# Self-attention of a one-layer perceiver kernel: element-wise work shared by GpSimd and VectorE is given to VectorE alone, two additions on GpSimd are moved

## The edit

GpSimd loses the `qk` products, the three adds that made the head sums of the last key, the probabilities of queries 2 and 3, and the weighted values and pair sums of query 3. VectorE makes them, with one more reduction for the last key's head sums; the two scratch tiles fall away. Each pair sum follows its own weighted values directly. On GpSimd `x1b` now waits for all products, and `x2b` for the last part of the three-way split.

```diff
             for t in range(S):
                 pool.wait_ge(s["var_eps_done"], 2 + t)
                 g.tensor_tensor(rstd[1][:, t:t + 1], ...)
-            for t in range(1, S):
-                pool.wait_ge(s["qkv_done"], t + 1)
-                g.tensor_tensor(qk[:, 0:t, t], qkv[:, 0:t, 0], qkv[:, t:t + 1, 1].to_broadcast([128, t, D]), ALU.mult)
-            pool.wait_ge(s["qk_pool"], S - 1)
-            by_head = qk[:, 0:S - 1, S - 1].rearrange("p q (h d) -> p q h d", d=HD)
-            g.tensor_tensor(head4[:], by_head[:, :, :, 0:4], by_head[:, :, :, 4:8], ALU.add)
-            g.tensor_tensor(head2[:], head4[:, :, :, 0:2], head4[:, :, :, 2:4], ALU.add)
-            g.tensor_tensor(sc0[:, 0:S - 1, S - 1], head2[:, :, :, 0], head2[:, :, :, 1], ALU.add)
+            pool.wait_ge(s["x1_done"], S)
+            pool.wait_ge(s["qk_done"], 2 * S - 1)
             g.tensor_tensor(x1b[:], x1[:], row_sb[:, 1, :]..., ALU.add).then_inc(s["x1b_done"], 1)
-            t = S - 1
-            q = slice(2, 4)
-            pool.wait_ge(s["expr_done"], 2)
-            g.tensor_tensor(pn[:, q], expd[:, q], expr[:, q]..., ALU.mult)
-            g.tensor_tensor(pv[:, t]..., pn[:, t]..., qkv[:, :, 2]..., ALU.mult)
-            g.tensor_tensor(pv2[:, t], pv[:, t, 0:2], pv[:, t, 2:4], ALU.add)
             for t in range(S):
                 pool.wait_ge(s["var_eps_done"], 2 + S + t)
                 g.tensor_tensor(rstd[2][:, t:t + 1], ...)
+            pool.wait_ge(s["xn3_lo"], S)
             g.tensor_tensor(x2b[:], x2[:], row_sb[:, 2, :]..., ALU.add).then_inc(s["x2b_done"], 1)
...
             def products(t):
                 dve.wait_ge(s["qkv_done"], t + 1)
+                if t:
+                    v.tensor_tensor(qk[:, 0:t, t], qkv[:, 0:t, 0], qkv[:, t:t + 1, 1].to_broadcast([128, t, D]), ALU.mult)
                 v.tensor_tensor(qk[:, t, 0:t + 1], ...)
             def head_sums(t):
...
-                if 0 < t < S - 1:
-                    dve.wait_ge(s["qk_pool"], t)
+                if t:
                     v.tensor_reduce(sc0[:, 0:t, t], qk[:, 0:t, t]..., AX.X, ALU.add)
...
-            probabilities(0, slice(0, 2))
+            halves(probabilities)
...
             weigh_values(0, 0, 2)
             weigh_values(0, 2, S)
             weigh_values(1, 0, S)
+            add_pairs(1)
             weigh_values(2, 0, S)
-            add_pairs(1)
             add_pairs(2)
+            weigh_values(3, 0, S)
+            add_pairs(3)
```

More of the change, by code:

```diff
@@ L148, in perceiver_layer @@
         qk = sb("qk", [128, S, S, D])
-        head4 = sb("head4", [128, S - 1, H, 4])
-        head2 = sb("head2", [128, S - 1, H, 2])
         sc0 = sb("sc0", [128, S, S, H])
@@ L200, in perceiver_layer @@
         rstd_done idx_done mask_zeroed mask_done slot_done xbp_done tor_zeroed tor_done pick_done pickw_done
-        gate_done gate_hi gate_rest gate_mid gate_rest2 gate3_done qkv_done qk_pool head4_done head2_done sc0_pool
-        x1b_done expr_done pn_pool pv_pool pv2_pool x2b_done wc_in fold_ps fold_done kq_ps kq_done vp_ps vp_done
+        gate_done gate_hi gate_rest gate_mid gate_rest2 gate3_done qkv_done
+        x1b_done expr_done x2b_done wc_in fold_ps fold_done kq_ps kq_done vp_ps vp_done
         score_done exp_done probT_ps probT_done wqkv_ps wqkv_done bqkv_ps bqkv_done turn_ps turn_done xnT_ps xnT_done
@@ L314, in _ @@
                 g.tensor_tensor(rstd[1][:, t:t + 1], var_eps[1][:, t:t + 1], half[:, 0:1], ALU.pow).then_inc(s["rstd_done"], 1)
-            for t in range(1, S):
-                pool.wait_ge(s["qkv_done"], t + 1)
-                g.tensor_tensor(qk[:, 0:t, t], qkv[:, 0:t, 0], qkv[:, t:t + 1, 1].to_broadcast([128, t, D]), ALU.mult).then_inc(s["qk_pool"], 1)
-            pool.wait_ge(s["qk_pool"], S - 1)
-            by_head = qk[:, 0:S - 1, S - 1].rearrange("p q (h d) -> p q h d", d=HD)
[L322 to L326, removed]
+            pool.wait_ge(s["x1_done"], S)
+            pool.wait_ge(s["qk_done"], 2 * S - 1)
             g.tensor_tensor(x1b[:], x1[:], row_sb[:, 1, :].rearrange("p (o d) -> p o d", o=1).to_broadcast([128, S, D]),
                             ALU.add).then_inc(s["x1b_done"], 1)
-            t = S - 1
-            q = slice(2, 4)
-            pool.wait_ge(s["expr_done"], 2)
[L334 to L341, removed]
             for t in range(S):
@@ L582, in products @@
                 dve.wait_ge(s["qkv_done"], t + 1)
+                if t:
+                    v.tensor_tensor(qk[:, 0:t, t], qkv[:, 0:t, 0], qkv[:, t:t + 1, 1].to_broadcast([128, t, D]), ALU.mult)\
+                        .then_inc(s["qk_done"], 1)
                 v.tensor_tensor(qk[:, t, 0:t + 1], qkv[:, t:t + 1, 0].to_broadcast([128, t + 1, D]), qkv[:, 0:t + 1, 1],
@@ L586, in head_sums @@
             def head_sums(t):
-                dve.wait_ge(s["qk_done"], t + 1)
+                dve.wait_ge(s["qk_done"], 2 * t + 1)
                 v.tensor_reduce(sc0[:, t, 0:t + 1], qk[:, t, 0:t + 1].rearrange("p k (h d) -> p k h d", d=HD), AX.X,
                                 ALU.add).then_inc(s["sc0_done"], 1)
-                if 0 < t < S - 1:
-                    dve.wait_ge(s["qk_pool"], t)
+                if t:
                     v.tensor_reduce(sc0[:, 0:t, t], qk[:, 0:t, t].rearrange("p q (h d) -> p q h d", d=HD), AX.X,
@@ L631, in add_toroidal @@
                 dve.wait_ge(s["tor_done"], 3 * S)
-                dve.wait_ge(s["sc0_done"], 2 * S - 2)
-                dve.wait_ge(s["sc0_pool"], 1)
+                dve.wait_ge(s["sc0_done"], 2 * S - 1)
                 v.scalar_tensor_tensor(out=sc[:, q].rearrange("p q k h -> p (q k) h"), in0=sc0[:, q].rearrange("p q k h -> p (q k) h"),
@@ L659, in _ @@
                 halves(step)
-            probabilities(0, slice(0, 2))
+            halves(probabilities)
             def weigh_values(q, k0, k1):
-                dve.wait_ge(s["pn_done" if q < 2 else "pn_pool"], 1)
+                dve.wait_ge(s["pn_done"], q // 2 + 1)
                 v.tensor_tensor(pv[:, q, k0:k1].rearrange("p k (h d) -> p k h d", d=HD),
@@ L952, in summed @@
                     else:
-                        pe.wait_ge(s["pv2_pool"], 1) if q == S - 1 else pe.wait_ge(s["pv2_done"], q)
+                        pe.wait_ge(s["pv2_done"], q)
                         term, last_k = pv2[:, q, k], S // 2 - 1
```

## What the kernel has to compute

```python
# self-attention, 16 heads of 8, over S = 4 positions, for each of 128 batch rows
xt  = layernorm(x) @ w_tor.T + b_tor
q, k, v = split(xt @ in_proj_w.T + in_proj_b)
scores = einsum('bhqd,bhkd->bhqk', q * scale, k) + toroidal_bias
o = einsum('bhqk,bhkd->bhqd', softmax(scores), v)
x = x + (o @ out_w.T + out_b)
# experts: tokens sorted by expert, two matrices per expert, gates, scatter-add
x = x + experts(layernorm(x)) + bias
```

## The kernel as it stood

| | |
|---|---|
| time, median of 3 | 79.17 us (79.15 to 80.37) |
| the profiled execution | 79.42 us, span 77.7 us, mean granted TensorE clock 0.974 |
| busy: TensorE / VectorE / ScalarE / GpSimd | 64.8 / 52.0 / 33.6 / 25.0 us |
| chain that ended last, shares | TensorE 39%, VectorE 10%, ScalarE 3%, GpSimd 2% |
| granted clock in fortieths of the span | 0.9 or more, but 0.5 and 0.7 in slices 18 and 19 (33.0 to 36.9 us) |
| TensorE idle before the turn of the last routing chunk, at 32.57 us | 1.17 us, until ScalarE's `takeT` |
| the four small `take` compares (L540): shortest, median, longest | 219, 500, 1008 ns |
| the four `pv` products (L665): shortest, median, longest | 633, 944, 1289 ns |
| gather (L976), 12 groups of three matmuls | 6.5 us busy, from 40.08 us to the end of the stage |

### One profiled run, no edit

One profiled execution on the slowest core, in us unless ns is written; L12 is line 12 of the kernel. 1 busy time (PEld: TensorE's weight loads), 2 busy tenths in 40 slices (PEclk: granted clock), 3 DMA queues, 4 the chain that ended last, 5 costly groups with the idle time before them and its releaser, 6 DMA issues.

```text
span 77.7 us, 1442 instructions
## 1 busy us (share of the span) xinstructions
PE 64.8 (83%) x479; PEld 46.5 (60%) x482; DVE 52.0 (67%) x177; ACT 33.6 (43%) x98; POOL 25.0 (32%) x61
## 2 busy tenths in 40 slices
PE   5998899999974299398989978979999999996800
PEld 1154687565530249266843336959999999995600
DVE  1154999999989999999889944035444444448630
ACT  3306368971532195731244276714624614613300
POOL 5408998234647993093143900000000000000000
PEclk9999999999999999957999999999999999999998
DMA  1998999994000000000000000000000000000022
GB/s 8 255 322 180 322 335 413 415 424 173 8 0 0 0 0 4 0 0 0 0 0 8 0 0 0 0 0 0 0 0 8 0 4 0 0 0 8 0 73 79
DMA packets 3628, 5.91 MB, mean 76 GB/s; under 512 B 673, under 2 KB 2338, under 8 KB 3618
## 3 DMA queue, kind: packets, MB, share of 16 engines
q1 hardware_dynamic: 3474, 5.52, 20.9%
q10 hardware_dynamic: 144, 0.26, 1.6%
HBM read 5.52 MB, written 0.26 MB: 74 GB/s over the span
## 4 chain that ended last, share of the span: by engine, by line
PE 39%; DVE 10%; ACT 3%; issue 3%; POOL 2%; POOLq 1%; DVEq 0%; ACTq 0%
PE bank L1006 11%; PE bank L1017 9%; PE bank L1035 7%; PE bank L955 4%; PE bank L1027 3%; DVE xn L577 2%; PE bank L976 2%; POOL rstd L345 2%; PE bank L794 2%; PE bank L962 1%; DVE yT L740 1%; DVE ys L744 1%; DVE x L691 1%; ACT ys L443 1%; DVE acc L772 1%
## 5 line engine op out<-in xcount | busy, mean ns | idle before, releaser
L1006 PE MATMUL bank<-xg,w_sb 128*128 128x144 f32 x64 | 9.4, 292 | 0.3 <-DVE xg L734 0.3
L1017 PE MATMUL bank<-hid,w_sb 128*128 128x144 f32 x64 | 9.2, 286 | 0.0
L1006 PEld LDWEIGHTS bank<-xg,w_sb 128*128 128x128 f32 x64 | 8.3, 191 | 0.7 <-issue 0.7
L1017 PEld LDWEIGHTS bank<-hid,w_sb 128*128 128x128 f32 x64 | 8.4, 191 | 0.0
L443 ACT ACTIVATE ys<-ys 128x128 bf16<-128x128 f32 x9 | 2.7, 309 | 12.6 <-DVE ys L744 12.6
L1035 PE MATMUL bank<-ys,takeT 128*128 128x128 bf16 x108 | 7.6, 219 | 0.1
L976 PE MATMUL bank<-take,xn 128*128 128x512 bf16 (+1 forms) x35 | 6.5, 326 | 0.8 <-ACT xn L423 0.5
L1035 PEld LDWEIGHTS bank<-ys,takeT 128*128 128x128 bf16 x108 | 6.6, 98 | 0.6 <-ACT ys L443 0.2
L895 PE MATMUL bank<-ident_b,take 128*128 128x128 bf16 x36 | 3.8, 226 | 3.8 <-DVE take L540 1.7
L436 ACT ACTIVATE hid<-bank 128x288 f32<-128x288 f32 x16 | 6.4, 398 | 0.6 <-PE bank L1006 0.4
L740 DVE COPY yT<-bank 128x144 f32<-128x144 f32 x8 | 3.3, 418 | 4.7 <-PE bank L1017 4.7
(11 more groups left out here) (139 smaller groups left out, 137.2 us busy)
## 6 DMA issues: line engine op xcount, KB each, us to landing
w_sb<-in_w SPq DMA_DIRECT2D x8, 512.0 KB, 8.3
ws_sb<-in_w_self SPq DMA_DIRECT2D x1, 320.0 KB, 4.4
wc_sb<-in_w_cross ACTq DMA_DIRECT2D x1, 256.0 KB, 3.1
x_sb<-in_x SPq DMA_DIRECT2D x1, 256.0 KB, 3.9
ctx_sb<-in_ctxT SPq DMA_DIRECT2D x1, 256.0 KB, 4.2
out<-acc SPq DMA_DIRECT2D x2, 128.0 KB, 2.7
row_sb<-in_rows SPq DMA_DIRECT2D x1, 192.0 KB, 4.4
idx_sb<-in_exp_idx SPq DMA_DIRECT2D x1, 4.0 KB, 3.8
```

Of the source, the lines that this page charges most:

```text
L1006: last = mm(bank[HR_BANK[e][c // 2]][:, c % 2 * CAP:(c % 2 + 1) * CAP], w1_sb[:, e, c * 128:(c + 1) * 128], xg[:, e], start=True, stop=True)
L1017: last = mm(bank[YT_BANK][:, 0:CAP], w2_sb[:, e, c], hidr[:, e % 2, c], start=(c == 0), stop=(c == FC - 1))
```

## Measured

New time over old: 0.9876, so faster.

78.27 us against 79.32 us (medians of 4 each), ratio 0.9876 (95% interval 0.9833 to 0.9919): 1.05 us faster, where 1.0 us was forecast. The profiled execution took 78.27 us, with a span of 76.2 us. VectorE has 7 more instructions and is busy for 50.6 us instead of 52.0 us; GpSimd for 17.6 us instead of 25.0 us. TensorE's idle time ahead of the last routing turn grew from 1.17 to 2.10 us.

A forecast was written before the change was run, and what follows sets the result against it. VectorE was taken to bound up to 31 us, the second norm's VectorE, GpSimd and ScalarE from 38.7 to 45 us, then TensorE. Gains of 0.35 and 0.95 us, less 0.3 us, gave 79.2 - 1.0 = 78.2 us, between 77.4 and 79.2 us.

The forecast's parts named there:

- VectorE's instructions stretch where a GpSimd tensor operation runs beside them: Slowdown on VectorE expected to go away: 1.3 us taken back on two compares and 0.3 us on one product.
- ends some 0.15 us earlier: Stage up to the scores: 1.5 us of added VectorE work against 1.3 and 0.3 us of slowdown taken back.
- The second norm 0.35 us earlier: After the weighted values: 1.7 us freed there, 1.2 us of added work, so the second norm comes 0.35 us earlier.
- 0.95 us on the chain: Second norm: with `x2b` moved, the last tile's normalisation falls from 1.29 us to about 0.34 us, saving 0.95 us.
- the gather gives back about 0.3 us: Gather behind the second norm: close to full by then, it takes about 0.3 us off the 1.3 us gain.
- The way to end slower: Before the last `summed` passes: TensorE idles some 2 us, its low clock holds for 20 passes, +1.85 us, giving 80.0 us.

## Afterwards

### Why the prediction was right

**The main cause.** The gain has two parts, and in both VectorE instructions no longer stretch beside a GpSimd tensor operation. The larger is the move of the bias-row sum `x2b`: it ran beside the last tile's normalisation, which stands on the chain, and made it last 1.29 us instead of 0.35 us. From that normalisation to the first copy of the gathered tokens the kernel took 3.45 us with the old place and 2.71 us with the new, whether the attention was the old or the new one: 0.74 us. The smaller is the attention's move, 0.60 us from the first product to that normalisation (21.31 us before, 20.71 us with this move alone, both with TensorE's idle gap filled and its clock full from 31 us on). The times are coarser. With the gap filled, the change without the `x2b` part took 79.06 us and the whole change 78.28 us, 0.78 us apart by the medians, but 0.46 us without two of the former's six executions, which lie above 80 us. Unfilled, the attention's move alone showed no gain clear of noise (79.28 us, ratio 0.9983, 0.9932 to 1.0034), less than the 0.60 us of the traces; that stays open. The traces give 1.33 us together; the medians gave 1.05 us, with 0.64 to 1.32 us by the interval of the ratio.

**"VectorE's instructions stretch where a GpSimd tensor operation runs beside them": shown.** With GpSimd's old work put back beside the changed kernel, into tiles that nothing reads, the time went to 81.39 us, 2.5% above the kernel before on the same chip, where the changed kernel, on its own chip, lies 1.2% below it, though VectorE ran the same list and waited for none of it. So giving VectorE more work is a gain only because GpSimd falls silent: the added instructions cost a little less than the stretching had cost.

Which instructions stretch can be read too. Two-input products and compares and the normalisation did; reductions did not: one of 256 columns took 0.41 us beside GpSimd's `x1b` as without it, and the copy out of the PSUM bank took 0.29 us beside `x2b` as without it. The Trainium skill, page "SBUF — State Buffer", section "Who interferes with whom", says that a VectorE instruction with two SBUF inputs, or in a two-port mode (which it says tensor_scalar can enter), contends with a GpSimd instruction that reads SBUF, that tensor_reduce does not on this chip, and that whoever starts first holds the port for its whole instruction. The trace agrees in what it can show, which is times and not ports: the normalisation under `x2b` ended 0.09 us after `x2b` did, and GpSimd was held up in turn, 1.74 us for `x1b` when a 512-column product had started 0.06 us ahead of it (28.08 us), against 1.28 us beside reductions alone. GpSimd's row of it in the kernel before:

```profile
28.14 1.74 POOL L328 TENSOR_TENSOR x1b<-x,row_sb 128x512 f32<-128x512 f32 x1
```

**The stage up to the scores "ends some 0.15 us earlier": right.** The forecast set 1.5 us of new products and reductions against 1.6 us of stretch taken back; from the first product to the scores it took 7.91 us instead of 8.08 us.

**"The second norm 0.35 us earlier": right in kind, too small.** It was 0.60 us. The forecast counted 1.7 us freed in the weighted values against 1.2 us added, 0.5 us net; measured, from the probabilities to the instruction behind the last pair sum, it was 0.25 us (4.20 against 4.45 us), so that term was too large. (With the 0.15 us up to the scores its terms add up to 0.65 us; why it put 0.35 us it doesn't say.) What it left without a figure is the wait for the first pair sum (of query 1's weighted values). In the kernel before, with its gap filled, TensorE waited 0.50 us for that sum, and VectorE in turn waited 0.30 us for TensorE before it could add up tile 1's residual (tiles count from 0):

```profile
38.72 0.29 DVE L691 TENSOR_TENSOR x<-bank,x1b 128x128 f32<-128x128 f32 x1 [0.30 <-PE bank L962]
```

With the attention moved, that wait is gone and VectorE sets the pace. Tile 1's residual came 0.75 us earlier, measured from the first product (15.85 against 16.60 us): 0.45 us by a shorter VectorE list (0.2 us up to the scores, 0.25 us behind them) and 0.30 us by the wait. Some 0.15 us of it went again, because then the first tile's `rstd` power on GpSimd came last. The wait might have gone by the earlier place of the pair sum alone, with GpSimd as busy as before. No run moves only that; so at most 0.30 us of the 0.60 us, an estimate from that row, may be owed to the order and not to GpSimd's silence.

**"0.95 us on the chain" for the normalisation, of which "the gather gives back about 0.3 us": 0.93 and 0.20 us.** The gather ran without a break from 41.13 us, 28 matmuls in 4.68 us, so it, and no longer the last tile, set the end of the stage. The forecast sum, 1.0 us, was nearer to the medians' 1.05 us than to the traces' 1.33 us, and that closeness is partly luck: by the traces the attention's term was 0.25 us too small and the give-back 0.1 us too large.

**The way to end slower, a longer idle time and a low clock over the later sums: it exists, but not in the median.** The idle time did grow to 2.10 us, and the granted clock fell to half behind it. With the attention's move alone, one profiled execution kept the low clock until 38.5 us; there TensorE's sums of queries 1 and 2 took 1.51 us instead of the 1.16 us of the kernel before, and tile 1's residual came at 39.16 us instead of 38.27 us in the changed kernel. But in the changed kernel's own profile the clock was back at about 35.3 us, and its four executions, with mean granted clocks from 0.951 to 0.995, took 77.96 to 78.48 us. Filling the gap, with the clock at 1.00 from 31 us on, left the stretch from the first product to the first copy of the gathered tokens at 23.43 us, as it was. So there the clock came back in time, while VectorE set the pace. How often it does not, these runs don't say.

### What to carry to other kernels

An instruction that takes several times its usual duration on VectorE is a reason to look at what GpSimd runs in the same microsecond. Work given to GpSimd to relieve VectorE can cost VectorE as much as it saves, so compare the stretched durations with what the instructions take alone. A filler on GpSimd that nobody waits for, such as a bias sum, belongs where VectorE reduces, reads PSUM or idles, never beside the one normalisation that a chain hangs on.

### What the runs showed of the hardware

A VectorE instruction caught behind a GpSimd one does not pay its whole duration again after the release. In the kernel before, a 128-column compare ended 0.08 us after GpSimd's operation (0.22 us alone), a 256-column product 0.29 us after it (0.42 us alone), a 512-column one 0.55 us after it (0.69 us alone): some 0.13 us of each was already spent when GpSimd let go. For the 128-column normalisation under `x2b`, 0.09 us after it and 0.35 us alone, it was 0.26 us. The two products, each under the GpSimd operation behind it:

```profile
33.71 1.29 DVE L665 TENSOR_TENSOR pv<-pn,qkv 128x256 f32<-128x256 f32 x1
33.58 1.13 POOL L337 TENSOR_TENSOR pv<-pn,qkv 128x512 f32<-128x512 f32 x1
...
34.92 1.21 DVE L665 TENSOR_TENSOR pv<-pn,qkv 128x512 f32<-128x512 f32 x1
34.79 0.79 POOL L341 TENSOR_TENSOR pv<-pv 128x256 f32<-128x256 f32 x1
```

Two kernels with the same instructions up to there can show TensorE's low clock until about 35.3 us in one execution (the changed kernel) and until about 38.5 us in another (the same with `x2b` back at its place, which runs later). One profile alone is a poor witness for a stretch in which the clock moves.
